# Keeping the turned context in memory between two attention stages, and another order of copies in the first

**Profile.** How to read it: one execution, slowest core, us unless ns; L and a number is a source line. 1 busy time by engine, 2 the same in 40 slices (tenths; PEclk the granted TensorE clock), 3 DMA queues, 4 the chain that set the end, 5 groups by cost and what they waited for, 6 DMA issues and landing times. The chain is left out here.

```text
span 4500.7 us, 63429 instructions
## 1 busy us (share of the span) xinstructions
PE 4154.1 (92%) x19532; PEld 2280.7 (51%) x19532; DVE 2495.7 (55%) x6163; ACT 1937.9 (43%) x4141; POOL 361.0 (8%) x289
## 2 busy tenths in 40 slices
PE   7999999999999999999995899997799999999998
PEld 3554554545544545455453344443455555555554
DVE  3534525525345254353543788885566666666665
ACT  3324324324243243342433767664354555554554
POOL 0000000000000000000001021122300000000000
PEclk9999999999999999999997899998899999999999
DMA  5003021030120310301203001011401111101110
GB/s 151 15 29 83 14 78 40 7 111 14 38 80 7 88 31 16 101 14 49 55 1 108 19 28 35 28 35 43 136 26 34 33 34 34 32 26 34 33 34 9
DMA packets 153520, 201.06 MB, mean 45 GB/s; under 512 B 8074, under 2 KB 77322, under 8 KB 152673
## 3 DMA queue, kind: packets, MB, share of 16 engines
q1 hardware_dynamic: 153313, 198.51, 15.0%
HBM read 178.83 MB, written 19.66 MB: 44 GB/s over the span
## 5 line engine op out<-in xcount | busy, mean ns | idle before, releaser
L773 PE MATMUL a_pj<-a_xT,a_wqo 128*128 128x400 f32 x1024 | 362.3, 505 | 12.7 <-issue 6.6
L809 PE MATMUL a_pj<-a_wv,a_cT 128*121 128x512 f32 x768 | 371.7, 608 | 0.0
L1436 PE MATMUL b_o<-b_w_out,b_hT 128*128 128x512 f32 x800 | 351.3, 597 | 20.7 <-DVE b_y L1308 20.7
L809 PE MATMUL a_pj<-a_wk,a_cT 128*121 128x512 f32 x768 | 354.9, 597 | 5.7 <-DMA a_kw<-in_L_xattn_kn_w_dram 5.7
L2160 PE MATMUL c_pj<-c_wvT,c_cT 128*121 128x512 f32 x768 | 352.2, 595 | 0.0
L877 PE MATMUL a_pj<-a_qo,a_wqo 128*128 128x400 f32 x1024 | 350.0, 500 | 0.7 <-DVE a_qo L577 0.7
L2157 PE MATMUL c_pj<-c_cT,c_wkT 128*128 128x361 f32 x1024 | 346.3, 476 | 0.0
L330 ACT COPY a_pT<-a_tb 121x384 f32<-121x384 f32 x256 | 122.4, 478 | 494.1 <-PE a_tb L853 494.1
L1114 ACT ACTIVATE b_sgn<-b_w_raw,b_nt 128x2048 bf16<-128x2048 f32 x150 | 299.9, 1999 | 52.3 <-DVE b_nt L1241 35.0
L853 PEld LDWEIGHTS a_tb<-a_ident,a_p 128*121 128x121 f32 x1248 | 170.8, 187 | 271.7 <-DVE a_p L621 178.6
L853 PE MATMUL a_tb<-a_ident,a_p 128*121 128x128 f32 x1248 | 192.2, 284 | 121.7 <-DVE a_p L621 120.6
(11 more groups left out here) (266 smaller groups left out, 6592.7 us busy)
## 6 DMA issues: line engine op xcount, KB each, us to landing
a_wqo<-in_L_xattn_Wq_dram SPq DMA_DIRECT2D x32, 1024.0 KB, 5.2
a_wqo<-in_L_xattn_Wo_dram SPq DMA_DIRECT2D x32, 1024.0 KB, 5.6
a_c_in<-in_ctx_dram SPq DMA_DIRECT2D x32, 484.0 KB
c_c_in<-in_ctx_dram SPq DMA_DIRECT2D x32, 484.0 KB
c_f_in<-in_L_ffn_factors_dram SPq DMA_DIRECT2D x8, 1024.0 KB, 5.5
a_c_in<-in_ctx_dram SPq DMA_DIRECT2D x32, 238.0 KB
c_c_in<-in_ctx_dram SPq DMA_DIRECT2D x32, 238.0 KB
a_x_in<-in_x_dram SPq DMA_DIRECT2D x8, 800.0 KB
```

The costliest lines, as they stand in the source:

```text
L773: last = nc.tensor.matmul(pj_bank(part, u)[:, 0:GT], wq_set(h // 4)[:, c, h % 4 * HD:(h % 4 + 1) * HD], xT[:, c, :], start=c == 0, stop=c ...
L809: last = nc.tensor.matmul(out, cT[:, jn % 2, c, e * EW:(e + 1) * EW], w[:, c, :], start=c == 0, stop=c == DC - 1)
L1436: mm = nc.tensor.matmul(ob[:], hT[:, m, :], w_out[:, m, :], start=m == 0, stop=m == NC_ - 1)
```

**Old kernel.**

- time, median of 3 runs: 4501.56 us (4500.38 to 4503.49)
- profiled execution: its own time / its span: 4502.53 us / 4500.7 us
- busy: TensorE, VectorE, ScalarE, GpSimd: 4154.1, 2495.7, 1937.9, 361.0 us
- TensorE busy, 1500 to 2000 us (first stage): 471.57 of 500 us
- TensorE busy, 2600 to 2700 us (second stage): 92.48 of 100 us
- TensorE busy, 3600 to 4000 us (third stage): 399.70 of 400 us
- VectorE and ScalarE busy in the same 400 us: 267.65 and 204.40 us
- share of the DMA engines, 1500 to 2000 / 3600 to 4000 us: 20% / 12%

**Reference program.**

```python
# layer 0: 16 query heads, 4 key/value heads of 128
q = rmsnorm(norm(x) @ Wq + bq, qn_w);  k = rmsnorm(ctx @ Wk + bk, kn_w);  v = ctx @ Wv + bv
x = x + softmax(q k^T / sqrt(128) + mask) v @ Wo
x = x + ternary_topk_ffn(norm(x))
# layer 1: 16 heads of 32, 8-bit query and output projections
q = w8a8(norm(x), wq, bq);  k = ctx @ wk.T + bk;  v = ctx @ wv.T + bv
x = x + w8a8(softmax(q k^T / sqrt(32) + mask) v, wo, bo)
x = x + norm(x) @ sum(factors) / sqrt(8) + bias
```

**Patch.** In the first stage `cT` of every batch is written to a new tensor `ctxT` in memory (128 x 1452 floats, 743 KB a batch) from SyncE's queue, once both halves have been copied; the copies into a buffer wait until the store before the last has landed. In the third stage one DMA a batch loads `cT` from `ctxT`; the loads of `ctx`, the 12 transposes a batch and their 4 copies are gone. In the first stage VectorE normalises the probabilities before it copies the attention output of the head before, in batches 1 to 3 of a group also before it copies keys; ScalarE takes the root for the keys (`key_root`) after the last exponentials instead of before them; and the layer norm of the next group's `x` is cut into pieces and moved from batch 2 to batch 3. The remaining edits merge semaphores, write two query heads as part of the loop, and rewrite constants and a comparison in the second stage with the same number of operations.

```diff
+            def store_context(part, g, n, jn):
+
+                for b in range(2):
+                    hold(sp, t_free[b], tn[b].at(part, g, ("cT", jn, 2 + b)) + 1, passed_sp)
+                hold(sp, c_st, 16 * n + 16, passed_sp)
+                sp.dma_start(ctxT[bass.ds(n, 1)].rearrange("o p c -> (o p) c"), cT[:, jn % 2].rearrange("p c e -> p (c e)")).then_inc(c_st, 16)
...
             def body(part, g):
                 for j in range(GB):
...
+                    if part == 1 or j < GB - 1:
+                        store_context(part, g, b + 1, j + 1)
...
+            def evict_one(part, g, jn, c, n):
+                act.wait_ge(c_st, 16 * n)
                 act.wait_ge(t_full[0], tn[0].at(part, g, ("cT", jn, c)) + 1)
                 nc.scalar.copy(cT[:, jn % 2, c, :], tb[0][:, 0:EP]).then_inc(t_free[0], 1)
...
             def body(part, g):
-                for h in range(2, NH):
-                    evict_query(part, g, h)
-                    if h % 4 == 0:
+                for h in range(NH):
+                    evict_query(g, h)
+                    if h and h % 4 == 0:
                         query_root(part, g, h // 4 - 1)
-                    square_query(part, g, h)
+                    square_query(g, h)
...
                     for t in range(TILES_A):
                         exponent(2, t)
-                    squares(1)
+                    if j == 0:
+                        squares(1)
                     evict_probs(part, g, j, 2, 0)
+                    if j:
+                        squares(1)
                     evict_probs(part, g, j, 2, 2)
                     squares(2)
 
+                    for t in range(TILES_A):
+                        exponent(3, t)
                     if ahead:
                         key_root(n)
-                    if part == 1 and j == GB - 2:
+                    if part == 1 and j == GB - 1:
                         ln_root(g + 2)
-                    for t in range(TILES_A):
-                        exponent(3, t)
                     evict_probs(part, g, j, 3, 0)
                     if ahead:
                         evict_keys(part, g, j + 1, 0)
...
-                    for h in range(2):
-                        evict_query(1, g, h)
-                        square_query(1, g, h)
...
-            def norm_stats(n):
+            def norm_stats(n, *batches):
 
                 dve.wait_ge(x_ld, n * 16)
-                for j in range(GB):
+                for j in batches:
                     last = nc.vector.bn_stats(stats[:, j, :], x_in[:, j, :])
                 last.then_inc(stats_set, 1)
-                hold(dve, stats_set, n, passed)
+
+            def norm_moments(n, made):
+                hold(dve, stats_set, made, passed)
                 for j in range(GB):
                     last = nc.vector.bn_aggr(mv[:, j, :], stats[:, j, :])
                 last.then_inc(mv_set, 1)
...
+            def evict_one(part, g, jn, c, n):
+                dve.wait_ge(c_st, 16 * n)
                 dve.wait_ge(t_full[1], tn[1].at(part, g, ("cT", jn, c)) + 1)
                 nc.vector.tensor_copy(cT[:, jn % 2, c, :], tb[1][:, 0:EP]).then_inc(t_free[1], 1)
...
                         for t in range(TILES_A):
                             scores(1, t)
                         normalise_left()
+                        evict_left(part, g, j)
                         key_sum(0)
-                        evict_left(part, g, j)
+                        normalise(1)
                         evict_pv(j, 0)
-                        normalise(1)
                         evict_probs(part, g, j, 1, 1)
                         key(1)
                     else:
...
                         evict_probs(part, g, j, 0, 1)
                         evict_value(part, g, j, 2, j % 2)
                         evict_left(part, g, j)
+                        if more:
+                            norm_stats(g + 2, 2, 3)
                         for t in range(TILES_A):
                             scores(1, t)
+                        normalise(1)
                         evict_pv(j, 0)
-                        normalise(1)
                         evict_probs(part, g, j, 1, 1)
                         key(0)
                     if more:
-                        norm_inverse(g + 2)
-                        norm_apply(0)
+                        norm_stats(g + 2, 0)
 
                     for t in range(TILES_A):
                         scores(2, t)
                     if j:
                         key_sum(0)
+                        normalise(2)
                         evict_pv(j, 1)
+                        evict_probs(part, g, j, 2, 1)
                         key(1)
-                        normalise(2)
-                        evict_probs(part, g, j, 2, 1)
                         key_sum(1)
                     else:
                         key_sum(1)
+                        normalise(2)
                         evict_pv(j, 1)
-                        normalise(2)
                         evict_probs(part, g, j, 2, 1)
                     if more:
-                        norm_apply(1)
+                        norm_stats(g + 2, 1)
+                        norm_moments(g + 2, 4 * g + 5)
                     key(2)
                     key_sum(2)
 
-                    if part == 1 and j == GB - 2:
-                        norm_stats(g + 2)
                     for t in range(TILES_A):
                         scores(3, t)
+                    normalise(3)
                     if ahead:
                         key_inverse(n)
                     evict_pv(j, 2)
-                    normalise(3)
                     evict_probs(part, g, j, 3, 1)
                     if ahead:
                         evict_value(part, g, j + 1, 0, (j + 1) % 2)
-                    if more:
-                        norm_apply(2)
                     if ahead:
                         evict_keys(part, g, j + 1, 1)
                         evict_keys(part, g, j + 1, 3)
                     if more:
                         evict_value(part, g, j + 1, 1, (j + 1) % 2)
-                        norm_apply(3)
+                        norm_inverse(g + 2)
+                        norm_apply(*range(GB))
                 if part == 1:
                     evict_x(1, g, 1)
                 evict_pv(GB - 1, KV - 1)
...
-                nc.vector.memset(rank8[:, n:n + 1], n + 1.0).then_inc(thr_set, 1)
+                nc.vector.memset(rank8[:, n:n + 1], n + 1.0 + MAGIC).then_inc(thr_set, 1)
-                link(nc.vector.tensor_scalar(idx[:], esum[:], -0.5, TOPK - N / 2, ALU.mult, ALU.add), wait=False)
+                link(nc.vector.tensor_scalar(idx[:], esum[:], -0.5 - 0.25 / (N - 2 * AIM), TOPK - N / 2 + MAGIC, ALU.mult, ALU.add), wait=False)
-                link(nc.vector.scalar_tensor_tensor(below[:], z[k], cut[:], z[k], ALU.is_lt, ALU.mult), wait=False)
+                link(nc.vector.scalar_tensor_tensor(below[:], z[k], cut[:], z[k], ALU.is_le, ALU.mult), wait=False)
...
 def order_c(part):
     todo = []
     if part == 0:
-        todo += [("cT", -1, c) for c in range(DC)] + [("qT", -1), ("q", -1), ("qq", -1)]
+        todo += [("qT", -1), ("q", -1), ("qq", -1)]
         todo += [("K", -1, 0), ("K", -1, 1), ("V", -1, 0), ("K", -1, 2), ("V", -1, 1)]
     for j in SLOTS[part]:
         ahead, behind, two = around(part, j)
         only = lambda use, *keys: list(keys) if use else []
         before = lambda r: [("Tp", j, r)] if behind else []
         todo += [("S", j, 0)] + before(0) + before(1) + [("K", j, 3)] + before(2) + before(3) + [("V", j, 2)]
-        todo += only(two, ("mT", j)) + only(ahead, ("cT", j, 1)) + only(behind, ("PVp", j)) + only(ahead, ("cT", j, 0))
-        todo += [("S", j, 1), ("T", j, 0, 0), ("T", j, 0, 1)] + only(two, ("mx", j, 0)) + only(ahead, ("cT", j, 2), ("cT", j, 3))
-        todo += only(two, ("mx", j, 1)) + [("T", j, 0, 2), ("T", j, 0, 3)] + only(behind, ("oA", j))
+        todo += only(two, ("mT", j)) + only(behind, ("PVp", j))
+        todo += [("S", j, 1), ("T", j, 0, 0), ("T", j, 0, 1)] + only(two, ("mx", j, 0), ("mx", j, 1))
+        todo += [("T", j, 0, 2), ("T", j, 0, 3)] + only(behind, ("oA", j))
         todo += only(ahead, ("K", j, 0)) + [("PV", j, 0)]
...
-        c_in, cT = sb("c_in", [EW, 2, EN, D]), sb("cT", [P, 2, DC, EP])
+        cT = sb("cT", [P, 2, DC, EP])
...
             def load_context(b, k):
-                sp.dma_start(c_in[:, k, 0:2, :], ctx[bass.ds(b, 1), 0:2 * EW, :].rearrange("o (c p) d -> p (o c) d", p=EW)).then_inc(c_ld[k], 16)
-                sp.dma_start(c_in[0:E - 2 * EW, k, 2, :], ctx[bass.ds(b, 1), 2 * EW:E, :].rearrange("o p d -> (o p) d")).then_inc(c_ld[k], 16)
+                sp.dma_start(cT[:, k].rearrange("p c e -> p (c e)"), ctxT[bass.ds(b, 1)].rearrange("o p c -> (o p) c")).then_inc(c_ld[k], 16)
...
-                        hold(sp, t_full[1], used(part, g, j), passed_sp)
```

(100 more changed lines are left out.)

2 lines of the change are left out of this document (removed).

**Forecast.** TensorE was taken to set the pace in both attention stages. From 4501.6 us, 50 us (third stage) and 70 us (first stage) were taken off, giving 4382 us, range 4350 to 4420.

**Outcome.** Change in run time: -3.1%.

The kernel after takes 4365.35 us (median of 4 runs, 4363.88 to 4365.66) against 4502.52 us before (median of 4 runs, 4500.38 to 4506.76, the three above among them): a ratio of 0.9694, 95% interval 0.9677 to 0.9710, or 137 us less. The range (4350 to 4420 us) holds it; the forecast of 4382 us was 17 us too high.

What follows compares the result with a forecast made beforehand.

Steps and rivals of the forecast that it cites:

- the 70 us forecast: First stage: 14.7 us a group of ended waits less 5.6 us of new ones, net 9 us a group, 70 us in all.
- the 50 us forecast: Third stage: 47 us from the transposes that go plus 3 us of idle time of the first turn.
- The third stage's transposes: Third stage: 384 transposes go with nothing replacing them on TensorE, about 1.5 us for each of 31 batches, 47 us.
- The third stage's start: Third stage: 3 us of the idle time of the first turn saved, and no new waits expected.
- Normalising before the copies: First stage: should end the 1.63 us waits in batches 1 to 3 and one of about 1.8 us in batch 0.
- The key root behind the exponentials: First stage: ends the 1.15 us wait of every batch, but a new wait for scaled keys costs 1.4 us a batch.
- The two query heads in the loop: First stage: the prediction gives this no term of its own.
- The stores: First stage: 743 KB a batch beside a DMA share of 20%, with a batch of slack, should cost nothing.
- The second stage: Second stage: keeps its operations, so no term in the sum.

**Why the prediction was right, and where its terms were off.**

The main cause of the 137 us is that TensorE, which sets the pace, hardly waits for probabilities in the first stage any more (120.6 us of waits became 11.0, at the price of 46.0 us of new waits for keys), and that in the third stage it no longer turns the context (1.43 us a batch). With the first stage's orders put back and the turned context still kept in memory the kernel took 4455.2 us; the order of work in the first stage is worth the 90 us from there to 4365.4.

That the sum came within 17 us is in part luck: the first stage gave 26 us more than the 70 us forecast and the rest 9 us less than the 50 us forecast (40.6 us), and the two misses offset each other.

- **The third stage's transposes, forecast 47 us: right.** A batch fell from 39.87 to 38.43 us, 44 us in all, and the stretch from the first key projection to the end by 47.4 us, with TensorE still busy for 399.7 of 400 us. Counting 1.5 us a batch, as the transposes overlap their neighbours, instead of their full 58.1 us of busy time, was what made it right.
- **The third stage's start, forecast as a gain of 3 us: missed, and of the wrong sign.** It became 4.5 us longer. The loads of the mixing factors now stand behind two loads of the context in SyncE's queue and not four; counted from the stage's first transpose they are issued 3.6 us sooner and GpSimd's second addition begins 5.2 us sooner, just when VectorE works on the first queries, and two of VectorE's operations took 4.49 and 4.61 us instead of 0.49 and 0.43. With GpSimd's additions held back until the queries were rounded they took 0.48 and 0.43 us, and the start fell from 44.5 to 36.5 us, 3.5 us below the 40.0 us before: the gain that was forecast was there, and the collision, which the prediction did not look for, ate it. The Trainium skill, "GPSIMD Engine Reference", section "Specifications", says that GpSimd shares its SBUF interfaces with VectorE, with contention for some forms of VectorE's instructions; the trace agrees, and shows both operations ending within 0.3 us of the addition beside them.
- **Normalising before the copies, forecast 4.9 us a group for batches 1 to 3 and 1.8 us for batch 0: the mechanism right, the size slightly low.** That is 54 us in 8 groups. With the copies put back in front the kernel took 4423.4 us, 58 us more, 48 us of it waits for probabilities. In batch 0 the trace before has no wait for probabilities of 1.8 us: it has one of 1.19 us, which went, and one of 0.64 us of the attention product for the leftover copy, which stayed.
- **The key root behind the exponentials, forecast to end waits of 1.15 us and make new ones of 1.4 us a batch: right.** By these terms the move loses 0.25 us a batch. The new wait is 46.0 us in 31 batches, 1.4 to 1.7 us each. With the root put back the kernel took 4362.9 us, the same within the intervals, and its first stage was 4.6 us shorter. This part of the change brought nothing and cost those 4.6 us.
With the statistics back in batch 2 and the key root back before the exponentials, the first stage was 27.4 us longer than with the root back alone: 13.2 us of waits and 14.2 us of slower matmuls. The Trainium skill, "TensorE: Matmul & The Clock Gate", section "What's actually happening", has the clock at full speed only while TensorE is active; the trace agrees, with 0.50 behind the wait and 1.00 in every stretch of the first stage of the kernel after from 60 to 2300 us.
- **The two query heads in the loop, forecast as nothing: missed.** A wait for ScalarE's squares, 5.4 us in all, is gone, also with the rest of the first stage's order put back, where the stage was still 5.2 us shorter than before.
- **The stores, forecast free: right.** With the old order and the stores a group took 296.3 us, against 296.45 us without them.
- **The second stage, forecast unchanged: nearly.** From the first work on its weights to the third stage's first transpose it took 747.1 us before and 749.4 us after; the other five runs with the change took 748.0 to 749.3 us. What the 1 to 2 us come from is open.

The forecast for the first stage was 70 us and it gave 96.2. The waits account for 69 us (109.6 and 5.4 gone, 46.0 new), of which 63.6 us stand against the 70 us forecast. The failed step of the sum is that it counted waits alone: two unchanged groups of matmuls lost another 22 us of busy time, 10.9 us in the value projections, where the clock had been low, and 11.4 us in the transposes of the probabilities, partly from the clock (6.6 us came back with the statistics in batch 2) and partly because behind a wait the six stretch to 0.92 us while VectorE finishes one tile after another, and take 0.82 us where all are ready. The last 5 us are not placed.

**What to carry to other kernels.**

Where one engine sets the pace, order the work of its feeders by what it needs next, and let copies that free a buffer for later come behind. A wait of that engine costs more than its length if the clock falls behind it, so look for the longest one first, not for the largest total. When work is taken out of a stage's start, look at what the engines then do side by side there.

**What the hardware showed that I had not expected.**

- With the layer norm's statistics back in batch 2, a single wait of 3.20 us was enough for a granted clock of 0.50 behind it, in each of 7 groups (0.50 to 0.52); six transposes then took 2.10 us instead of 0.92. Behind the waits of up to 1.7 us that the kernel after still has, the clock stayed at 1.00.
- A VectorE operation on 100 x 512 floats from SBUF took 4.49 or 4.61 us instead of 0.48 or 0.43 while GpSimd added 128 x 2048 floats. GpSimd's two additions took 9.13 us for both, as long as without such company, so VectorE paid for all of it. Not every operation pays: a statistics operation of VectorE on 100 x 512 floats began at 3101.35 us, beside the next addition (3101.30 us), and took its usual 0.69 us.
- ScalarE's change of table took 1.28 us and nothing more: the root began 0.01 us after the load's end (705.19 + 1.28 = 706.47, and 706.48 us).
